# Placing the weighing products of two key steps next to each other in an attention kernel's common order

**Trace summary.** How to read it: one execution, slowest core, us unless ns; L and a number is a source line. 1 busy time by engine, 2 the same in 40 slices (tenths; PEclk the granted TensorE clock), 3 DMA queues, 4 the chain that set the end, 5 groups by cost and what they waited for, 6 DMA issues and landing times.

```text
span 298.1 us, 4782 instructions
## 1 busy us (share of the span) xinstructions
PE 269.2 (90%) x1594; PEld 153.8 (52%) x1594; DVE 202.2 (68%) x670; ACT 138.0 (46%) x232; POOL 48.4 (16%) x45
## 2 busy tenths in 40 slices
PE   0899886989698969999999999999999999999996
PEld 0746544534363313344334433342457777778996
DVE  3019899876489997999989997986448365436111
ACT  1142553343135405658984698568753433435000
POOL 0961464476400000340000000000000000000000
PEclk9999999899799966999999999999999999999999
DMA  7920000004566415796010000000000000000111
GB/s 200 351 103 0 3 0 0 1 0 147 173 180 213 123 27 142 229 334 149 2 29 3 2 3 2 0 4 0 3 0 2 0 1 2 0 0 0 55 35 55
DMA packets 13585, 19.18 MB, mean 64 GB/s; under 512 B 2600, under 2 KB 10632, under 8 KB 13560
## 3 DMA queue, kind: packets, MB, share of 16 engines
q1 hardware_dynamic: 13560, 18.87, 21.2%
HBM read 14.37 MB, written 4.19 MB: 62 GB/s over the span
## 4 chain that ended last, share of the span: by engine, by line
PE 60%; DVE 16%; issue 8%; ACT 7%; DMA 5%; SPq 3%; POOL 0%; DVEq 0%; ACTq 0%; POOLq 0%
PE pair L758 11%; PE pv L705 9%; PE bank L674 9%; PE pair L688 8%; PE bank L804 8%; DMA region_a<-in_wo_t 3%; ACT region_a L928 3%; PE pair L552 3%; DVE junk L1148 3%; PE pair L694 2%; PE pv L758 2%; SPq L461 2%; PE pair L649 1%; DVE ss L1045 1%; PE pair L768 1%
## 5 line engine op out<-in xcount | busy, mean ns | idle before, releaser
L1148 DVE CUSTOM_DVE_ANT_0 junk<-bank,cst 128x512 bf16<-128x512 f32 (+1 forms) x192 | 95.8, 552 | 12.9 <-PE bank L674 12.4
L928 ACT ACTIVATE region_a<-pair 128x1024 f32<-128x1024 f32 (+3 forms) x96 | 74.0, 814 | 43.5 <-PE pair L694 28.9
L674 PE MATMUL bank<-k_stack,q_stack 96*128 96x512 bf16 (+1 forms) x192 | 53.9, 346 | 5.2 <-DMA k_stack<-spread 2.6
L688 PE MATMUL pair<-q_stack,k_stack 99*128 99x512 bf16 (+3 forms) x192 | 51.1, 335 | 1.0 <-ACT region_a L928 1.0
L705 PE MATMUL pv<-region_a,vals 128*32 128x512 f32 (+3 forms) x384 | 40.9, 498 | 0.1
L674 PEld LDWEIGHTS bank<-k_stack,q_stack 96*128 96x128 bf16 x192 | 17.1, 100 | 44.4 <-DVE mpart L1148 30.8
L688 PEld LDWEIGHTS pair<-q_stack,k_stack 99*128 99x128 bf16 x192 | 17.7, 99 | 17.1 <-ACT region_a L928 7.6
L694 PE MATMUL pair<-later_b,ident_b 128*128 128x128 bf16 x128 | 25.2, 219 | 0.0
L804 PE MATMUL bank<-w_down_hi,hidden 128*128 128x256 f32 x128 | 23.0, 282 | 0.0
L959 ACT ACTIVATE vals<-pair 128x512 f32<-128x512 f32 x16 | 9.6, 598 | 25.5 <-PE pair L768 25.4
L804 PEld LDWEIGHTS bank<-w_down_hi,hidden 128*128 128x128 f32 x128 | 19.8, 189 | 0.0
(11 more groups left out here) (134 smaller groups left out, 416.3 us busy)
## 6 DMA issues: line engine op xcount, KB each, us to landing
spread<-region_c SPq DMA_DIRECT2D x8, 384.0 KB, 2.9
q_stack<-spread SPq DMA_DIRECT2D x48, 64.0 KB, 2.2
k_stack<-spread SPq DMA_DIRECT2D x48, 64.0 KB, 2.3
x_t<-in_xt SPq DMA_DIRECT2D x2, 512.0 KB, 9.1
region_b<-in_x SPq DMA_DIRECT2D x2, 512.0 KB, 10.1
region_c<-in_win_t SPq DMA_DIRECT2D x1, 1024.0 KB, 4.9
region_c<-in_wup_t SPq DMA_DIRECT2D x1, 1024.0 KB, 7.0
region_c<-in_wdown_t SPq DMA_DIRECT2D x1, 1024.0 KB, 11.6
```

The source lines that it names most:

```text
L674: nc.tensor.matmul(bank[use % RING][:, 0:keys], q_stack[0:KROWS, g, i // QT, j, i % QT * P:(i % QT + 1) * P], k_stack[0:KROWS, g, k, j, 0: ...
L688: last = nc.tensor.matmul(pair[m % 2][:, e, 0:BANK - q0], k_stack[0:KROWS + MROWS, g, b // QT, j, b % QT * P:(b % QT + 1) * P], q_stack[0: ...
L928: nc.scalar.activation(probs[:, m % PRING, :, 0:columns], pair[m % 2][:, :, 0:columns], ACT.Exp, scale=HD ** -0.5).then_inc(exp_ready, 1)
L1148: nc.vector.tensor_tensor_reduce(junk[:, use % RING, 0:keys], bank[use % RING][:, 0:keys], cst[:, mask:mask + keys], 1.0, LOWEST, ALU.add, ...
```

**Old kernel.**

| | before |
|---|---|
| time, median of 3 | 298.88 us (298.65 to 299.45) |
| profiled execution, its own time | 299.9 us |
| its span in the profile | 298.1 us |
| TensorE busy | 269.2 us (90%) |
| VectorE busy | 202.2 us (68%) |
| ScalarE busy | 138.0 us (46%) |
| weighing products, line 705 | 384 matmuls, 40.9 us |
| row maxima, line 1148 | 192 on VectorE, 95.8 us |
| exponents, line 928 | 96 on ScalarE, 74.0 us |

**Computes.**

```
def _attention(x, Wq, Wk, Wv, Wo):
    q, k, v = heads(x @ Wq.T), heads(x @ Wk.T), heads(x @ Wv.T)
    scores = einsum('bqhd,bkhd->bhqk', q, k) / sqrt(HD)
    scores = where(causal, scores, finfo.min)
    probs = softmax(scores, axis=-1)
    return einsum('bhqk,bkhd->bqhd', probs, v) @ Wo.T
...
mod = MOD_SCALE * tanh(attn @ A)
gate = silu(h @ W_in.T + mod * (h @ A) @ B)
mlp_out = gate * (h @ W_up.T) @ W_down.T
```

**Change tried.** The list is built with the weighings of two consecutive key steps as one entry. Such a double weighing becomes possible when the last exponent of the second step is done (`2 * step + 3` where it was `2 * step + 1`), and both are then put into the list one behind the other. The instructions, the buffers and the waits are the same; the places in the list change.

```
+WEIGHED_TOGETHER = 2
...
-        if 2 * step + 1 in exp_done:
-            at_weigh = max(exp_done[2 * step + 1], pv_free if STEPS[step % NSTEP][1] == 0 else 0)
+        if 2 * step + 3 in exp_done:
+            at_weigh = max(exp_done[2 * step + 3], pv_free if STEPS[step % NSTEP][1] == 0 else 0)
...
         else:
-            order.append((kind, step))
-            c, b, q0 = STEPS[step % NSTEP]
-            pe = start + (BANK - q0) * 1.83
-            weighed[step] = pe
+            pe = start
+            for _ in range(WEIGHED_TOGETHER):
+                order.append((kind, step))
+                c, b, q0 = STEPS[step % NSTEP]
+                pe += (BANK - q0) * 1.83
+                weighed[step] = pe
+                step += 1
             if b == (c + 1) * BANK // P - 1:
                 act = max(act, pe + handoff) + 480
                 pv_free = act + handoff
-            step += 1
```

**Effect.** The kernel now needs 4.0% more time.

| | before | after |
|---|---|---|
| time, median | 299.16 us (298.65 to 299.61) | 310.85 us (310.09 to 312.05) |
| ratio, with its 95% interval | | 1.0403 (1.0359 to 1.0447) |
| profiled execution, its own time | 299.9 us | 312.05 us |
| its span in the profile | 298.1 us | 310.3 us |

A forecast was written before the change was run, and what follows sets the result against it. The prediction took TensorE to bound the attention stage, with VectorE and ScalarE close behind. Its terms, -3.6 us saved fills, +3.6 us for VectorE and +1.6 us for exponents, gave +1.6 us: 300.5 us, range 296.0 to 304.0.

The forecast's parts named there:

- 5.2 us of waiting: Attention stage: two costs of the double weighings, 3.6 us for VectorE lacking full banks and 1.6 us for ScalarE's exponents.
- strongest rival: Attention stage: pairs and ring uses fill all TensorE gaps, only 3.6 us of saved fills count, 295.3 us; faster had 0.34.
- The saved fill: TensorE's weighings: filling and draining the column groups paid once per double, about 0.15 us at 24 pairs, 3.6 us less.
- VectorE's starving: Row maxima beside double weighings: VectorE runs out of full banks, some 0.2 us net per pair over 18 pairs, 3.6 us.
- TensorE's waits for ScalarE: Exponents around full double weighings: ScalarE idles about 0.9 us, counted as 0.1 us on each of 16 pairs, 1.6 us.

**Why the prediction was wrong.**

The forecast was 300.5 us (296 to 304), a little slower; the kernel took 310.85 us. The direction, given 0.50, came out. The cost did not: the forecast set 5.2 us of waiting against the time saved, and what was measured is 11.7 us of loss with some 3 us saved, so nearly 15 us. (Its strongest rival, 295.3 us, lay outside its own range.)

**The main cause.** The change puts two weighings into one block that holds TensorE for up to 1.85 us where it was 0.99, and TensorE feeds both other engines of this stage: it fills three PSUM banks with scores for VectorE's row maxima (the ring uses) and forms pairs of scores for ScalarE's exponents. VectorE runs out of full banks in the block and ScalarE out of pairs; behind it the pairs follow each other closely, and TensorE waits for ScalarE in turn. ScalarE's part is shown: with each exponent taken over half of its columns on both lists the loss fell from about 12 us to 7.3 us by the medians (303.04 against 295.73) and 5.0 us between the profiled executions. With double weighings in the last of the four groups of heads alone, which has no row maxima beside it, the tail (from the last row maxima to the last sum of the weighings) took 26.7 us instead of 22.8 for the same 193 matmuls at a granted clock of 1.00; with weighings that wait as long but stand alone it took 23.9 us. VectorE's part is argued: with the exponents halved it still waited 11.6 us (120 to 199 us) for banks, against 4.9 us, but no run took work off VectorE alone.

**What comes from the doubling and what from the later readiness.** In the changed list the first of two weighings must wait for the exponents of the second, and the forecast put no cost on that. With this condition alone, and the weighings single, the list from the row maxima of the fifth of the eight units (a unit is a group of heads with half of the queries) to those of the last is entry for entry the list before, and the stretch took 50.2 us (50.3 before). So the 4.8 us that the changed kernel loses there (55.1 us) come from the doubling. Ahead of the fifth unit's maxima the condition does change the list: there the late single weighings lost 3.7 us and the changed kernel 4.3 us. From 115 to 125 us the granted clock was 0.50 and 0.57 with the late single weighings, 0.79 and 1.00 in the changed kernel and 0.86 and 1.00 before, so how much of the 4.3 us is the later readiness stays open.

**The saved fill was right in size.** The forecast took about 0.15 us of each weighing as a cost paid once for two that stand together. It measured 0.13 us (1.85 us against 2 x 0.99), by an estimate 3.0 us in all, where 3.6 us were forecast. The Trainium skill, in TensorEngine Tiling (Array Packing), section Key Properties, says that "Changing tiling mode (not just tile) drains the TensorE". The trace agrees as far as two weighings side by side hold TensorE 0.13 us less than two apart; that the drain is what they save was not tried.

**VectorE's starving was mis-sized.** The forecast gave VectorE two full banks and the rest of one, let it lack about 0.6 us per double weighing, and took off nearly as much for two single ones: 0.2 us net, 3.6 us in all. Its 2.3 us from the start of the block to the next maximum came out (2.2 us), but VectorE had work for 1.0 us of them and not for 1.7, so 1.2 us pass idle behind each full double weighing (two key steps of 512 columns). The credit was too high as well: the waits before the change had a mean of 0.32 us (6.4 us in 20 waits from 120 to 199 us), half of the 0.63 us of the one row that the forecast went by, the longest of them. In the same stretch the changed kernel's VectorE waited 13.1 us in 15 waits. These 6.7 us more are idle time of VectorE and not all time lost: with row maxima placed between the two weighings by the list's builder its waits fell to 7.5 us, and the kernel still took 308.68 us. The Trainium skill, in Perfetto Trace Analysis, section Optimization Strategy, says of a gap that repeats on the engine that should be saturated that it "can mean there isn't enough SBUF/PSUM for the next tile to be allocated". Here the repeated gap of 1.2 us, with three banks, is on VectorE, which TensorE feeds; no run had more banks.

**TensorE's waits for ScalarE were mis-sized.** The forecast took ScalarE to have two exponents in hand, 1.94 us, found 0.9 us of idle time behind a full double weighing, and counted 0.1 us for each of 16, 1.6 us. In the full double weighing that starts at 159.2 us ScalarE had 0.8 us in hand and then stood idle for 2.29 us. But its idle time is not the cost: its waits for pairs, from 120 to 199 us, were 23.6 us before and 22.7 us after, as it had stood idle behind single weighings too (1.12 us behind one). What grew is TensorE's waiting for it: the pairs behind the block come in a row with two PSUM buffers, and TensorE's waits ahead of pairs in the same stretch (weight loads and matmuls) went from 3.0 + 0.6 to 6.0 + 2.6 us. Halving the exponents took 4 to 7 us off the loss, some three to four times the term. With double weighings in the last group alone the kernel took 304.16 us against 298.63 us of its own comparison.

**Terms were added that are one resource.** The forecast summed a term for the row maxima and one for the exponents. But TensorE's turns given to one are taken from the other. With ring uses moved between the two weighings, and the changed list left as it was otherwise, the kernel took 311.57 us, with pairs moved there 313.68 us; neither won anything back. With ring uses placed there by the list's builder the last maxima left at 199.0 us, as before, yet the kernel took 308.68 us: 33 weighings stood ahead of those maxima instead of 35, and the rest came behind them. With single weighings in the last group on top of that it took 304.14 us, so 5 us remained even then. The parts therefore do not add up to exact shares.

**What to carry to other kernels.**

Where one engine feeds two others in turn, the length of its longest block counts as well as the switches saved: compare the block with what each fed engine has in hand when it starts, and take the idle time per block from many rows of the trace, not from one. A turn given to one stream is taken from another. And before an experiment is read as a delay without the block, compare the lists: here the list with the delay alone was the old list over the whole stretch that was compared.

**What was not expected of the hardware.**

In the tail of the changed kernel's profile, behind the last row maxima, the granted clock fell to 0.79 and 0.78 (208 to 216 and 216 to 224 us), where it had been 1.00 before. TensorE had been busy for 2.60 of the 5 us from 208 to 213; from 213 to 218 the clock was 0.50, the lower of its two levels. A double weighing of 512 columns took 3.52 us there instead of 1.85:

```profile
216.15 3.52 PE pv L708 x16
```

That is 1.7 us of the 3.1 us by which the tail is longer in this execution. The fall is not needed for a slow tail: with the double weighings in the last group alone the tail took 26.7 us with the clock at 1.00. But that tail has 193 matmuls and the changed kernel's has 154, so the two do not show that the fall costs nothing.
